# Attention and experts on one core: keys, residual and first tokens are loaded in other places and pieces

## The chip, the cores and the metric

The kernel is one program on one core of a Trainium2 chip. The metric is the device time of one execution in microseconds, the median over runs. Engines are called PE (TensorE), DVE (VectorE), ACT (ScalarE), POOL (GpSimd) and SP (SyncE, which here only issues DMAs).

## The reference

Two layers on `x` (2 x 512 tokens of 1024, float32), the first with a context of 2 x 1024 tokens. The kernel computes all of it with numbers split in a high and a low part.

```
def xattn(latents, context):                      # latents = layernorm(x)
    kv = concatenate([context, latents], axis=1)  # 1536 tokens a batch
    q = rms_norm(heads(latents @ Wq), q_norm_w)   # 32 heads of 128
    k = rms_norm(heads(kv @ Wk), k_norm_w)        # 8 KV heads, 4 query heads each
    v = heads(kv @ Wv)
    return softmax(q @ k.T / sqrt(128)) @ v @ Wo
def ffn(x):                                       # 64 experts of rank 16, the top 16 gated
    G = scatter(softmax(top_k(x @ Wr.T, 16)))
    return 2.0 * sum_k((x @ A[k].T) * G[:, k] @ B[k].T)
x = x + xattn(layernorm(x), ctx)
x = x + ffn(layernorm(x))
```

## The kernel before

Three stages follow each other. `projections` (to 905 us) computes keys, values and queries and stores them in DRAM (`k_s`, `v_s`, `q_s`); `attention` (to about 2370 us) reads them back head by head; `experts` is not touched by the change.

**Projections.** The work is a list `UNITS` of 128 tokens by 512 columns. A unit is 8 rows of 128 inputs, three matmuls each (high x high, high x low, low x high), so 24 matmuls into one of six banks of `ps_u`. The first 12 units are keys of batch 0: units 0 to 7 for the context's tokens, 8 to 11 for the latents. Weights and context tokens come as `ITEMS` of 1 MB: "w" is 4 rows x 512 columns, "c" is 8 rows x 256 tokens. SP loads an item into one of the two places of `stage_a`; ACT copies it to the high part (`split_hi`: `w_hi`, or `arena_a` for tokens), DVE subtracts to the low part (`split_lo`: `w_lo`, `arena_b`). The first `SPECIAL` items are split ahead of the loop over slots and counted by `s_flo`. The latents, 128 tokens a tile, are loaded by `load_rows` into `xt` (a part of `rows`), normed at the slots of `NORM_AT` (L523, L491), transposed by PE behind the units of `SPREAD_AT` (L325, into `ps_x`) and split into `kvx_hi` and `kvx_lo` (L410, L516); units 8 to 11 wait for tiles 0 to 3.

After each unit ACT squares it (L385), DVE sums and scales (L444 to L459), ACT and POOL split it into 16 bits, SP transposes it by DMA and ACT stores it.

**Attention.** Each engine runs the same list of slots, 96 for each KV head: 2 batches (a *half* of 48 slots) x 4 query heads x 12. Every stage of the work has a lag in slots: scores at 12 (L1055, one chunk of 512 keys a slot, three chunks for 128 queries), exponentials at 15 (L1124), the two halves of the probabilities at 16 (L1135 on ACT, L1162 on DVE), their DMA transposes from `rows` into `pt` by SP at 17 and 18 (L926), P.V from 30 on (L1090), the output projection with `wo` from slot 81 on (L1074, added to `acc` at L1196). PE may not write the scores of 128 queries before the exponential of two before is through. `Loads` and `fetch` issue the loads of keys, queries and values:

```
                    if s == start + 2:
                        sp.wait_ge(s_score, tiles(k, start - HALF - 1))
                        loads.key(sp, k, b, 0)
                    if s == start + LAG_S - 1:
                        for c in range(1, NCH):
                            sp.wait_ge(s_score, tiles(k, start - NCH + c - 1))
                            loads.key(sp, k, b, c)
```

`k16` has four places: chunk 0 of either batch has its own, chunks 1 and 2 are shared by both batches, and `chunks` sets the order 1, 2, 0 for the last 128 queries of a half. The residual `x` is loaded into `acc` in one DMA ahead of slot 0 (L973). The largest value of batch 1 goes over DRAM to all partitions: `to_dram` at slot 2, `from_dram` at slot 8 (both SP, the second waits for the first to land), `scales` on DVE at slot 28.

SP issues everything in the order of its program, and one queue holds its loads and transposes.

Of the kernel before, what the change touches and what calls it, by code (L numbers as in the profile page):

```python
# [55 lines left out]
def projections(nc, sems, x, ctx_t, w_kvq, q_norm, k_norm, ident, rows, arena_a, arena_b, loads, s_st, k_s, v_s, q_s,  # L56
# [19 lines left out]
    SPECIAL = 3  # L76
# [3 lines left out]
    with ExitStack() as ctx:  # L80
# [33 lines left out]
        s_flo = sem("a_flo")  # L114
        s_x = [sem("a_x0"), sem("a_x1")]
# [57 lines left out]
        ITEMS = [("w", 0, 0, -1), ("c", 0, 0, -1), ("w", 0, 1, -1), ("c", 0, 1, 0), ("c", 0, 2, 1), ("c", 0, 3, 3),  # L173
# [11 lines left out]
        for i in range(2, len(ITEMS)):  # L185
            LOAD_AT.setdefault(ITEMS[i - 2][3] + 1, []).append(i)

# [14 lines left out]
        def raw_of(i, like):  # L202
            return stage[:, i % 2, :].rearrange("p (j n) -> p j n", j=like.shape[1])
# [4 lines left out]

        def wait_split(eng, i):

            if i < SPECIAL:
                eng.wait_ge(s_flo, 2 * (i + 1))
            else:
                eng.wait_ge(s_lo, LO_PARTS * (i + 1 - SPECIAL))

# [10 lines left out]
        def sync(sp):  # L226
            def load(i):
# [5 lines left out]
                if i >= 2:  # L233
                    wait_split(sp, i - 2)
                sp.dma_start(stage[:, i % 2, :].rearrange("p (j n) -> p j n", j=src.shape[1]),
                             src).then_inc(s_stage[i % 2], 16)
# [5 lines left out]

            load(0)
            load(1)
            for i in LOAD_AT[0]:
                load(i)
                if i == SPECIAL - 1:
                    for tt in range(2):
                        load_rows(tt)
# [39 lines left out]
        def tensor(pe):  # L289
            pe.wait_ge(s_id, 2)  # L290

            def product(u):
                b, kind, c, t, ch = UNITS[u]
                hi, lo, cols = tokens(t)
                for j in range(DC):
                    if u == 0 and j in (0, WROWS // 2, WROWS, WROWS + WROWS // 2):
                        pe.wait_ge(s_flo, {0: 3, WROWS // 2: 4, WROWS: 5, WROWS + WROWS // 2: 6}[j])
                    elif u and u == FIRST[ch] and j % WROWS == 0:
# [5 lines left out]
            for u in range(NU):  # L304
                b, kind, c, t, ch = UNITS[u]
                if kind == "k" and c == 0 and u:
# [23 lines left out]
        def scalar(act):  # L330
# [3 lines left out]
            def split_hi(i):  # L334
                kind, n, p, _ = ITEMS[i]
                hi, lo = split_target(i)
                act.wait_ge(s_stage[i % 2], 16 * (i // 2 + 1))
# [6 lines left out]

            for i in range(SPECIAL):
                split_hi(i)
# [29 lines left out]
            for s in range(NU + LAG_E + 1):  # L376
                early = [i for i in SPLIT_AT.get(s, []) if i < 2 * SPECIAL]
# [41 lines left out]
        def vector(dve):  # L419
            for i in range(SPECIAL):  # L420
# [1173 lines left out]
```

## Time and profile before

| | before |
|---|---|
| median of 3 runs | 2587.26 us (2587.01 to 2592.89) |
| the profiled execution | 2583.99 us |
| its span | 2582.2 us |
| PE, DVE, ACT, POOL busy | 96%, 67%, 52%, 22% |

The span is the time from the first to the last instruction of the profiled execution, which takes 1.8 us more as a whole. A busy share is a mean over stages with different limits; the stages are read one by one.

### The profile page before, as it was taken

What the parts mean: (1) busy time and instruction counts of PE and PEld (TensorE: products, weight loads), DVE (VectorE), ACT (ScalarE), POOL (GpSimd) and SP (SyncE); (2) the same over time, 40 slices, a digit from 0 to 9 for tenths busy, and PEclk for the clock granted to TensorE, in tenths of its full rate; (3) what the DMA queues carried; (4) which work ended last, traced back from release to release, by engine and by line L of the source; (5) the groups of instructions that cost most, each with busy time, mean ns of one, the idle gap of its engine ahead of it and who ended that gap; (6) DMA issues with size and microseconds to landing.
All of it is one profiled execution on the core that took longest, in us unless ns stands there. A gap on an engine that the chain in (4) does not pass through costs nothing. (4 is left out here: it accounts for less than half of the span.)

```text
span 2582.2 us, 31902 instructions
## 1 busy us (share of the span) xinstructions
PE 2488.0 (96%) x10944; PEld 1577.6 (61%) x10944; DVE 1720.5 (67%) x3125; ACT 1353.2 (52%) x1998; POOL 564.3 (22%) x488
## 2 busy tenths in 40 slices
PE   7999999999999968999999999999999999999999
PEld 6888888888888823444444444444444444446777
DVE  6421366535551168888888888888888888884742
ACT  4321254334441167777777777677777777771210
POOL 1210022222220013214214232132132132321421
PEclk9999999999999989999999999999999999999999
DMA  7742499657882289989999999899899999992411
GB/s 219 162 118 82 91 238 225 159 127 163 194 196 66 82 187 206 195 159 199 184 183 187 178 186 193 165 201 191 158 200 186 186 188 177 191 175 61 127 54 37
DMA packets 1169314, 417.92 MB, mean 162 GB/s; under 512 B 1046784, under 2 KB 1125120, under 8 KB 1169152
## 3 DMA queue, kind: packets, MB, share of 16 engines
q1 hardware_dynamic: 1022944, 369.59, 68.3%
q10 hardware_dynamic: 146208, 46.29, 7.2%
q8 instruction: 87, 1.43, 0.2%
q14 instruction: 75, 0.61, 0.1%
HBM read 138.94 MB, written 46.14 MB: 72 GB/s over the span
## 5 line engine op out<-in xcount | busy, mean ns | idle before, releaser
L1162 DVE SCALAR_TENSOR_TENSOR rows<-e,small,rows 128x512 f16<-128x512 f32 (+1 forms) x512 | 592.7, 1158 | 56.0 <-ACT rows L1135 44.2
L1170 DVE TENSOR_REDUCE small<-ps_s 128x1 f32<-128x512 f32 x768 | 523.1, 681 | 57.1 <-PE ps_s L53 53.3
L1124 ACT ACTIVATE e<-ps_s,small 128x1536 f32<-128x1536 f32 x256 | 417.4, 1630 | 266.2 <-DVE small L1201 264.6
L1135 ACT ACTIVATE rows<-e,small 128x512 f16<-128x512 f32 (+1 forms) x512 | 449.9, 925 | 64.2 <-DVE small L1182 53.6
L51 PE MATMUL ps_s<-kq 128*128 128x512 f16 x768 | 293.9, 383 | 39.6 <-ACT e L1124 20.4
L51 PE MATMUL ps_o<-pt,v 128*128 128x512 f16 x768 | 299.2, 390 | 12.1 <-DMA pt<-rows 12.1
L51 PE MATMUL ps_u<-w_hi,kvx_hi 128*128 128x512 f32 x768 | 299.0, 389 | 0.0
L53 PE MATMUL ps_u<-w_hi,kvx_lo 128*128 128x512 f32 x768 | 298.8, 389 | 0.0
L52 PE MATMUL ps_u<-w_lo,kvx_hi 128*128 128x512 f32 x768 | 298.8, 389 | 0.0
L52 PE MATMUL ps_s<-kq 128*128 128x512 f16 x768 | 293.9, 383 | 0.0
L53 PE MATMUL ps_s<-kq 128*128 128x512 f16 x768 | 293.8, 383 | 0.0
L53 PE MATMUL ps_o<-pt,v 128*128 128x512 f16 x768 | 292.4, 381 | 0.0
L52 PE MATMUL ps_o<-pt,v 128*128 128x512 f16 x768 | 292.3, 381 | 0.0
L1074 PE MATMUL ps_m<-wo_hi,arena_b 128*128 128x512 f32 x624 | 268.9, 463 | 10.3 <-DVE acc L1196 8.0
L286 POOL TENSOR_TENSOR rows<-kn,rows 128x512 f16<-128x512 f32 x112 | 135.5, 1209 | 641.2 <-ACT rows L391 641.2
L444 DVE TENSOR_REDUCE ss<-kn 128x4 f32<-128x512 f32 x112 | 76.7, 685 | 214.1 <-ACT kn L385 213.9
L51 PE MATMUL ps_u<-w_hi,arena_a 128*128 128x512 f32 x512 | 204.1, 399 | 14.5 <-DVE arena_b L424 14.5
L385 ACT ACTIVATE kn<-ps_u 128x512 f32<-128x512 f32 x112 | 66.7, 596 | 284.4 <-PE ps_u L53 283.3
L52 PE MATMUL ps_u<-w_lo,arena_a 128*128 128x512 f32 x512 | 203.3, 397 | 0.0
L53 PE MATMUL ps_u<-w_hi,arena_b 128*128 128x512 f32 x512 | 203.2, 397 | 0.0
L51 PEld LDWEIGHTS ps_o<-pt,v 128*128 128x128 f16 x768 | 74.5, 97 | 198.5 <-issue 160.7
L1074 PE MATMUL ps_m<-wo_hi,o_rest 128*128 128x512 f32 x368 | 186.6, 507 | 4.4 <-DVE acc L1196 1.7
(153 smaller groups left out, 3696.5 us busy)
## 6 DMA issues: line engine op xcount, KB each, us to landing
stage_a<-in_w_kvq SPq DMA_DIRECT2D x48, 1024.0 KB, 5.9
q_s<-t ACTq DMA_DIRECT2D x128, 128.0 KB, 4.3
kq<-q_s SPq DMA_DIRECT2D x64, 256.0 KB, 3.3
w_raw<-in_wo SPq DMA_DIRECT2D x64, 256.0 KB, 3.5
k_s<-t ACTq DMA_DIRECT2D x96, 128.0 KB, 2.2
v_s<-e_v ACTq DMA_DIRECT2D x48, 256.0 KB, 2.3
kq<-k_s SPq DMA_DIRECT2D x48, 256.0 KB, 3.9
v_raw<-v_s SPq DMA_DIRECT2D x48, 256.0 KB, 3.5
```

Of the source, the lines that this page charges most:

```text
L51: nc.tensor.matmul(out, w_hi, x_hi, start=start, stop=False)
L52: nc.tensor.matmul(out, w_hi, x_lo, start=False, stop=False)
L53: return nc.tensor.matmul(out, w_lo, x_hi, start=False, stop=stop)
L286: nc.gpsimd.tensor_tensor(n16[:, n % 2, 1, :], kn[:, n % 2, :], n16[:, n % 2, 0, :], ALU.subtract)\
L385: nc.scalar.activation(kn[:, n % 2, :], ps_u[:, s % RU, :], ACT.Square).then_inc(s_sq, 1)
L444: nc.vector.tensor_reduce(ss[:, n % 2, 0, :], kn[:, n % 2, :].rearrange("p (h d) -> p h d", h=HPC), AX.X, ALU.add).then_inc(s_ssum, 1)
L1074: last = nc.tensor.matmul(wo_bank(k, b, u), o_half[:, qs], w_half[:, h, ws], start=z == 0, stop=z == NP - 1)
L1124: nc.scalar.activation(e32[:, t % 2, :, :].rearrange("p c q -> p (c q)"), ps_s[:, t % 2, :, :].rearrange("p c q -> p (c q)"), ACT.Exp, bia ...
L1135: nc.scalar.activation(p16[:, t % 2, 0, part.start * CW:part.stop * CW], e32[:, t % 2, part, :].rearrange("p c q -> p (c q)"), ACT.Copy, s ...
L1162: nc.vector.scalar_tensor_tensor(p16[:, t % 2, 1, part.start * CW:part.stop * CW], e32[:, t % 2, part, :].rearrange("p c q -> p (c q)"), r ...
L1170: nc.vector.reduce_max(mx[:, t % 2, i:i + 1], ps_s[:, t % 2, chunks(t // QT, t % QT)[i], :], AX.X)\
```

## The change

Four things.

1. The items 0 to 2 (w, c, w) become eight loads: two rows of the weights and two of the tokens by turns. The weights' pieces go to both places of `stage_a`, the tokens' pieces to `xt`. Items 0 to 2 are split piece by piece, item 3 in halves with them, and PE works through units 0 and 1 together, two rows of both at a time. The latents' first rows are loaded behind them.
2. `NORM_AT` and `SPREAD_AT` of the first batch's latents move.
3. Keys: six places (`k16` holds batch 0's three chunks and batch 1's first, `k_apart` batch 1's other two), loads at slots 1, 4 and 7 of a half, the order of chunks always 0, 1, 2. `w_raw` and the copy `vx_all` change places in memory.
4. The residual is loaded in eight DMAs, one every fourth slot from 28 on; `from_dram` of batch 1 moves to slot 24 and its `scales` to slot 36.

```
-    SPECIAL = 3
+    SPECIAL = 4
+    FINE = DC // 2
+    N_FINE = 2 * FINE + 2
...
-        NORM_AT = {0: 0, 2: 1, 5: 2, 7: 3, B1 - 6: 4, B1 - 4: 5, B1 + 1: 6, B1 + 3: 7}
-        SPREAD_AT = {2: 0, 4: 1, 7: 2, 9: 3, B1 - 2: 4, B1: 5, B1 + 3: 6, B1 + 5: 7}
+        NORM_AT = {2: 0, 3: 1, 6: 2, 7: 3, B1 - 6: 4, B1 - 4: 5, B1 + 1: 6, B1 + 3: 7}
+        SPREAD_AT = {4: 0, 5: 1, 8: 2, 9: 3, B1 - 2: 4, B1: 5, B1 + 3: 6, B1 + 5: 7}
...
+        def fine(i):
+            if i < 2 * FINE and i % 2 == 0:
+                g = i // 2
+                rws = slice(2 * g, 2 * g + 2)
+                raw = stage[:, g // 2, g % 2 * (PIECE // 2):(g % 2 + 1) * (PIECE // 2)]
+                return raw.rearrange("p (j n) -> p j n", j=2), w_hi[:, 0, rws, :], w_lo[:, 0, rws, :]
+            if i < 2 * FINE:
+                rws = slice(i - 1, i + 1)
+                raw = xt.rearrange("p r (j n) -> p (r j) n", n=CTX_PIECE)
+                return raw[:, rws, :], kvc_hi[:, rws, 0:CTX_PIECE], kvc_lo[:, rws, 0:CTX_PIECE]
+            rws = slice((i - 2 * FINE) * FINE, (i - 2 * FINE + 1) * FINE)
+            hi, lo = split_target(SPECIAL - 1)
+            return raw_of(SPECIAL - 1, hi)[:, rws, :], hi[:, rws, :], lo[:, rws, :]
...
+            for i in range(2 * FINE):
+                rws = slice(i // 2 * 2, i // 2 * 2 + 2)
+                src = ctx_view[:, rws, 0:CTX_PIECE] if i % 2 else w_view[:, rws, COLUMN[0] * CW:(COLUMN[0] + 1) * CW]
+                sp.dma_start(fine(i)[0], src).then_inc(s_raw[i], 16)
+            load(3)
+            load(4)
+            wait_split(sp, 2)
+            load_rows(0)
+            load(5)
+            load_rows(1)
...
-            for u in range(NU):
+            for g in range(FINE):
+                pe.wait_ge(s_flo, 2 * g + 2)
+                for u in range(2):
+                    cols = slice(u * P, (u + 1) * P)
+                    for j in (2 * g, 2 * g + 1):
+                        last = split_matmul(nc, ps_u[:, u, :], kvc_hi[:, j, cols], kvc_lo[:, j, cols],
+                                            w_hi[:, 0, j, :], w_lo[:, 0, j, :], j == 0, j == DC - 1)
+                    if g == FINE - 1:
+                        last.then_inc(s_unit, 1)
+
+            for u in range(2, NU):
...
     def key_place(self, b, c):
-        return b if c == 0 else c + 1
+
+        return self.k_apart[:, :, c - 1, :] if b and c else self.k16[:, :, self.NC if b else c, :]
...
+        ACC_AT = {2 * KT + 4 + 4 * i: i for i in range(NB * QT)}
...
-                    if s == start + 2:
-                        sp.wait_ge(s_score, tiles(k, start - HALF - 1))
-                        loads.key(sp, k, b, 0)
-                    if s == start + LAG_S - 1:
-                        for c in range(1, NCH):
-                            sp.wait_ge(s_score, tiles(k, start - NCH + c - 1))
+                    for c in range(NCH):
+                        if s == start + 1 + 3 * c:
+                            sp.wait_ge(s_score, tiles(k, start - HALF - 1))
                             loads.key(sp, k, b, c)
...
-                if isinstance(k, int) and k == 0 and s == 8:
+                if isinstance(k, int) and k == 0 and s == 2 * KT:
                     spread.from_dram(sp, 1)
+                if isinstance(k, int) and k == 0 and s in ACC_AT:
+                    i = ACC_AT[s]
+                    sp.dma_start(acc[:, i, :], x[i * P:(i + 1) * P, :]).then_inc(s_acc, 16)
...
-            sp.dma_start(acc[:, :, :], x.rearrange("(t p) d -> p t d", p=P)).then_inc(s_acc, 16)
```

The rows of SP's program show the order of issue at three places. The first is the start of the kernel: `stage_a<-in_w_kvq` is a load of weights, `in_ctx_t` of context tokens, `in_x` of latents, and the names behind "waits" are semaphores (`a_flo` counts the first low parts, `a_lo` the later ones). Before:

```order
1 L235 DMA stage_a<-in_w_kvq 128x4x512
2 L235 DMA stage_a<-in_ctx_t 128x8x256
3 L235 DMA stage_a<-in_w_kvq 128x4x512 [waits a_flo]
4 L241 DMA rows<-in_x 128x1024 x2
5 L235 DMA stage_a<-in_ctx_t 128x8x256 [waits a_flo] x2
```

And with the change:

```order
1 L269 DMA stage_a<-in_w_kvq 128x2x512
2 L269 DMA rows<-in_ctx_t 128x2x256
3 L269 DMA stage_a<-in_w_kvq 128x2x512
4 L269 DMA rows<-in_ctx_t 128x2x256
5 L269 DMA stage_a<-in_w_kvq 128x2x512
6 L269 DMA rows<-in_ctx_t 128x2x256
7 L269 DMA stage_a<-in_w_kvq 128x2x512
8 L269 DMA rows<-in_ctx_t 128x2x256
9 L257 DMA stage_a<-in_ctx_t 128x8x256 [waits a_flo] x2
10 L263 DMA rows<-in_x 128x1024 [waits a_flo]
11 L257 DMA stage_a<-in_ctx_t 128x8x256 [waits a_flo]
12 L263 DMA rows<-in_x 128x1024
```

Three loads of 1 MB, the third behind a wait, became eight that wait for nothing, and the latents' rows moved behind the next two pieces of tokens.

The second place is where SP goes over to attention: `acc<-in_x` is the residual, `v_x` the largest values in DRAM and `vx_all` their copy on all partitions, `pt<-rows` the transposes of the probabilities. Before:

```order
178 L973 DMA acc<-in_x 128x8x1024 [waits a_st0,a_kq2,a_st1,a_kq1,a_kq0]
179 L636 DMA v_x<-vx 128x1 [waits v_vx]
180 L640 DMA vx_all<-v_x 128x128 [waits v_down]
181 L926 DMA_TRANSPOSE pt<-rows 128x12x128 [waits b_pv,b_hi]
182 L926 DMA_TRANSPOSE pt<-rows 128x12x128 [waits b_pv,b_lo]
```

With the change:

```order
184 L673 DMA v_x<-vx 128x1 [waits a_st0,a_st1,a_kq2,v_vx,a_kq1,a_kq0]
185 L962 DMA_TRANSPOSE pt<-rows 128x12x128 [waits b_pv,b_hi]
186 L962 DMA_TRANSPOSE pt<-rows 128x12x128 [waits b_pv,b_lo]
187 L962 DMA_TRANSPOSE pt<-rows 128x12x128 [waits b_pv,b_hi]
188 L962 DMA_TRANSPOSE pt<-rows 128x12x128 [waits b_pv,b_lo]
189 L962 DMA_TRANSPOSE pt<-rows 128x12x128 [waits b_pv,b_hi]
190 L677 DMA vx_all<-v_x 128x128 [waits v_down]
191 L962 DMA_TRANSPOSE pt<-rows 128x12x128 [waits b_pv,b_lo]
192 L962 DMA_TRANSPOSE pt<-rows 128x12x128 [waits b_pv,b_hi]
193 L962 DMA_TRANSPOSE pt<-rows 128x12x128 [waits b_pv,b_lo]
194 L990 DMA acc<-in_x 128x1024
195 L748 DMA kq<-q_s 128x2x512 [waits b_score]
```

The residual left the place ahead of `v_x`, and the wait for `v_x` (`v_down`) moved behind five transposes.

The third place is the start of the first half of batch 1, where the keys are loaded (`kq<-k_s`, `k_apart<-k_s`). Before:

```order
205 L697 DMA kq<-k_s 128x2x512 [waits b_score]
206 L926 DMA_TRANSPOSE pt<-rows 128x12x128 [waits b_pv,b_hi]
207 L926 DMA_TRANSPOSE pt<-rows 128x12x128 [waits b_pv,b_lo]
208 L709 DMA kq<-q_s 128x2x512 [waits b_score]
209 L926 DMA_TRANSPOSE pt<-rows 128x12x128 [waits b_pv,b_hi]
210 L703 DMA v_raw<-v_s 128x512 [waits b_vlo]
211 L926 DMA_TRANSPOSE pt<-rows 128x12x128 [waits b_pv,b_lo]
212 L959 DMA w_raw<-in_wo 128x512 [waits b_wlo]
213 L926 DMA_TRANSPOSE pt<-rows 128x12x128 [waits b_pv,b_hi]
214 L926 DMA_TRANSPOSE pt<-rows 128x12x128 [waits b_pv,b_lo]
215 L703 DMA v_raw<-v_s 128x512 [waits b_vlo]
216 L697 DMA kq<-k_s 128x2x512 [waits b_score] x2
```

With the change:

```order
216 L736 DMA kq<-k_s 128x2x512 [waits b_score]
217 L962 DMA_TRANSPOSE pt<-rows 128x12x128 [waits b_pv,b_hi]
218 L962 DMA_TRANSPOSE pt<-rows 128x12x128 [waits b_pv,b_lo]
219 L736 DMA k_apart<-k_s 128x2x512 [waits b_score]
220 L990 DMA acc<-in_x 128x1024
221 L748 DMA kq<-q_s 128x2x512 [waits b_score]
222 L962 DMA_TRANSPOSE pt<-rows 128x12x128 [waits b_pv,b_hi]
223 L742 DMA v_raw<-v_s 128x512 [waits b_vlo]
224 L962 DMA_TRANSPOSE pt<-rows 128x12x128 [waits b_pv,b_lo]
225 L736 DMA k_apart<-k_s 128x2x512 [waits b_score]
```

The second and third load of keys moved from behind six more transposes to behind two and four, with pieces of the residual between them.

## Rows read from the trace of the kernel before

**Rows 1.** Waits of PE over the whole span: total us, times, longest.

```profile
PE ps_s L51 <- ACT e L1124: 20.4, 6, 13.4
PE ps_s L51 <- DMA kq<-k_s: 17.9, 15, 2.8
PE ps_u L51 <- DVE arena_b L424: 14.5, 1, 14.5
PE ps_o L51 <- DMA pt<-rows: 12.1, 6, 2.8
```

**Rows 2.** Windows, one KV head in attention: length, then each engine's busy us.

```profile
1283.00:1466.00 183.00, 178.42 (x793) 88.03 (x792) 157.10 (x283) 130.09 (x183) 46.60 (x42) 1.00 0.94 183
```

**Rows 3.** Timeline of the start: begin, duration, engine, line, what, idle before.

```profile
8.75 2.00 ACT L343 ACTIVATE w_hi<-stage_a 128x1024 fp32r<-128x1024 f32 x2 [5.79 <-DMA stage_a<-in_w_kvq]
...
12.06 2.01 ACT L343 ACTIVATE arena_a<-stage_a 128x1024 fp32r<-128x1024 f32 x2 [1.32 <-DMA stage_a<-in_ctx_t]
...
13.15 2.36 DVE L424 TENSOR_TENSOR arena_b<-stage_a,arena_a 128x1024 fp32r<-128x1024 f32 x2 [0.96 <-ACT arena_a L343]
...
14.53 0.76 PE L51 MATMUL ps_u<-w_hi,arena_a 128*128 128x512 f32 x1 [14.53 <-DVE arena_b L424]
...
15.09 0.63 PE L52 MATMUL ps_u<-w_lo,arena_a 128*128 128x512 f32 x1
...
15.52 0.63 PE L53 MATMUL ps_u<-w_hi,arena_b 128*128 128x512 f32 x1
...
20.07 0.40 PE L52 MATMUL ps_u<-w_lo,arena_a 128*128 128x512 f32 x1
...
20.31 0.40 PE L53 MATMUL ps_u<-w_hi,arena_b 128*128 128x512 f32 x1
```

**Rows 4.** Timeline of SP where attention begins.

```profile
908.01 0.39 SPq L973 DMA_DIRECT2D acc<-in_x  x1
...
925.89 0.32 SPq L640 DMA_DIRECT2D vx_all<-v_x  x1
```

**Rows 5.** Timelines of ACT and DVE in the same stretch.

```profile
915.00 1.63 ACT L1124 ACTIVATE e<-ps_s,small 128x1536 f32<-128x1536 f32 x1 [1.60 <-DVE small L1201]
...
919.59 1.63 ACT L1124 ACTIVATE e<-ps_s,small 128x1536 f32<-128x1536 f32 x1 [0.64 <-DVE small L1201]
...
932.13 1.76 ACT L1135 ACTIVATE rows<-e,small 128x512 f16<-128x512 f32 x2 [10.59 <-DMA pt<-rows]
...
935.14 1.63 ACT L1124 ACTIVATE e<-ps_s,small 128x1536 f32<-128x1536 f32 x1 [1.25 <-DVE small L1201]
...
933.49 0.75 DVE L1162 SCALAR_TENSOR_TENSOR rows<-e,small,rows 128x512 f16<-128x512 f32 x1 [11.17 <-DMA pt<-rows]
```

**Rows 6.** The page's DMA issues: count, size, median us from issue to landing.

```profile
kq<-k_s SPq DMA_DIRECT2D x48, 256.0 KB, 3.9
...
pt<-rows SPq DMA_TRANSPOSE x512, 3.9
...
rows<-in_x SPq DMA_DIRECT2D x8, 512.0 KB, 6.1
```

**Rows 7.** Timeline of PE at a half's start, around one wait for keys.

```profile
1081.98 0.38 PE L53 MATMUL ps_o<-pt,v 128*128 128x512 f16 x1
...
1083.36 0.39 PE L51 MATMUL ps_s<-kq 128*128 128x512 f16 x1 [1.00 <-DMA kq<-k_s]
```

**Rows 8.** Windows with loads alone; the last number is GB/s.

```profile
5.00:10.00 5.00, 0.00 (x0) 0.00 (x0) 0.16 (x1) 1.25 (x2) 0.00 (x0) 1.00 0.98 343
910.00:920.00 10.00, 5.66 (x20) 1.89 (x18) 8.08 (x15) 7.24 (x11) 7.11 (x7) 0.85 1.02 403
```

**Rows 9.** Timeline behind unit 9: transposes of latents and their low part.

```profile
75.36 1.03 PE L325 MATMUL ps_x<-ident,rows 128*128 128x128 f32 x8
...
78.06 1.28 DVE L516 TENSOR_TENSOR kvx_lo<-ps_x,kvx_hi 128x512 fp32r<-128x512 f32 x2
```

**Rows 10.** Waits of PE from 1100 to 2375 us.

```profile
PE ps_o L51 <- DMA pt<-rows: 0.2, 1, 0.2
```

More of the change, by code:

```diff
@@ L114, in projections @@
         s_flo = sem("a_flo")
+        s_raw = [sem(f"a_raw{i}") for i in range(2 * FINE)]
         s_x = [sem("a_x0"), sem("a_x1")]
@@ L184, in projections @@
         LOAD_AT = {}
-        for i in range(2, len(ITEMS)):
+        for i in range(6, len(ITEMS)):
             LOAD_AT.setdefault(ITEMS[i - 2][3] + 1, []).append(i)
@@ L241, in load_rows @@
                 sp.dma_start(xt[:, tt % 2, :], x[tt * P:(tt + 1) * P, :]).then_inc(s_x[tt % 2], 16)
[L243 to L249, printed above, removed]
+            ctx_view = ctx_t[0].rearrange("(j p) t -> p j t", p=P)
+            for i in range(2 * FINE):
[8 more added lines that the diff above has]
+            load_rows(1)
             for s in range(1, NU + 1):
@@ L343, in split_hi @@
                     nc.scalar.activation(hi[:, rws, :], raw_of(i, hi)[:, rws, :], ACT.Copy).then_inc(s_hi, 1)
-            for i in range(SPECIAL):
-                split_hi(i)
+            for i in range(N_FINE):
+                raw, hi, lo = fine(i)
+                if i < 2 * FINE:
+                    act.wait_ge(s_raw[i], 16)
+                else:
+                    act.wait_ge(s_stage[0], 16)
+                nc.scalar.activation(hi, raw, ACT.Copy).then_inc(s_hi, 1)
             def place_free(o):
@@ L376, in scalar @@
             for s in range(NU + LAG_E + 1):
-                early = [i for i in SPLIT_AT.get(s, []) if i < 2 * SPECIAL]
+                early = [i for i in SPLIT_AT.get(s, []) if i < SPECIAL + 2]
                 for i in early:
@@ L492, in vector @@
                                             ln_r[:, tt % 2, 1:2], ALU.subtract, ALU.mult).then_inc(s_xn, 1)
-                early = [i for i in SPLIT_AT.get(s, []) if i < 2 * SPECIAL]
+                early = [i for i in SPLIT_AT.get(s, []) if i < SPECIAL + 2]
                 for i in early:
@@ L685, in __init__ @@
         self.o_first = take(arena_b, 2 * SQ).rearrange("p (h q) -> p h q", h=2)
+        self.k_apart = None
         self.k_s, self.v_s, self.q_s = k_s, v_s, q_s
@@ L719, in first, with attention @@
             self.value(eng, 0, 0, m)
-def attention(nc, sems, stores, banks, small, score_scale, spread, e32, loads, wo, x, wr_t, acc, ident, p16, stage, hgw, norm, s_wr):
+def attention(nc, sems, stores, banks, small, score_scale, spread, e32, w_raw, loads, wo, x, wr_t, acc, ident, p16, stage, hgw, norm, s_wr):
     NCH = SK // CW
@@ L765, in attention @@
         o_rest = sb("o_rest", [P, NB * GRP - 2, SQ], F32R)
-        w_raw = sb("w_raw", [P, CW])[:, :]
+        loads.k_apart = sb("k_apart", [P, 2, NCH - 1, CW], F16)
+        spread.all[1] = sb("vx_all1", [P, P])[:, :]
         oraw = sb("oraw", [P, SQ])[:, :]
@@ L836, in splits @@
             return k * (2 * GRP) + (2 * GRP + i + 1)
-        def chunks(n, i):
-            return (1, 2, 0) if n % GRP == GRP - 1 and i == QT - 1 else (0, 1, 2)
         def at(k, s, lag, step=KT):
@@ L1174, in run @@
                 for s in slots(k):
-                    if k == 0 and s == 2 * KT + 4:
+                    if k == 0 and s == 3 * KT:
                         spread.scales(dve, 1)
@@ L1528, in cross_attention_and_experts @@
         spread = Spread(nc, outer, 2.0 ** -15)
-        spread.all[1] = vx_all[:, :]
         loads = Loads(nc, outer, kq16, v16, v_raw, arena_b, k_s, v_s, q_s)
@@ L1538, in cross_attention_and_experts @@
             s_wr = ctx.enter_context(nc.semaphore("c_wr"))
-            second = attention(nc, outer, stores, banks, small, score_scale, spread, e32, loads, wo, x_rows, wr_t, acc, ident, p16,
+            second = attention(nc, outer, stores, banks, small, score_scale, spread, e32, w_raw, loads, wo, x_rows, wr_t, acc, ident, p16,
                                stage, hgw, norm, s_wr)
```

51 lines of the change are left out of this document (24 added, 27 removed).

## The prediction

> **What bounds the kernel now.** I first read who waits for whom on TensorE. Over the whole span it waits for little, and three of the four largest sums are at places that the change touches: 20.4 us for the exponentials, 13.4 of them at once, 17.9 us in 15 waits for keys (`kq<-k_s`), and 14.5 us before the very first matmul. The fourth, 12.1 us for transposed probabilities, is touched only from the side [rows 1]. Then the windows: in a stretch of 183 us inside attention PE is busy for 178, DVE for 157 and ACT for 130, so TensorE sets the pace there and its waits are time [rows 2]. Then the timelines of the three places.
>
> At the start TensorE waits for two splits. The first weights (1 MB) let ACT start at 8.75, the first tokens (1 MB) land at 12.06, and the split of the tokens' first half ends at 13.15 + 1.2 = 14.4; the first matmul starts at 14.53. The first matmuls stand 0.43 us apart, later ones 0.23, and that goes with any start [rows 3].
>
> Where attention begins, SP issues the whole residual (4 MB, L973) at 908.01. The 0.5 KB store of the values' maxima (`v_x`) is queued behind it; SP waits at L640 for it to land, goes on at 925.89, and all transposes of probabilities come after that in SP's order [rows 4]. So ACT, which starts an exponential every 4.6 us (915.00, 919.59), stands for 10.59 us until 932.13, and the exponential after it starts at 935.14 where 924.2 was due: 10.9 us late [rows 5]. TensorE's 13.4 us are the same stall. In this stretch softmax on ACT and DVE is the bound: only scores, and then P.V, are on TensorE.
>
> At each half (one batch of one KV head, 48 slots) the keys of chunks 1 and 2 are issued at slot 11 and wanted at slots 13 and 14, since the two batches share their place. They take 3.9 us to land [rows 6]. The longest of the 15 waits is 2.8 us [rows 1].
>
> **The change part by part.** The sum is made against the profiled execution, 2583.99 us (span 2582.2 and 1.8 around it). That lies 3.3 us under the median of the runs, 2587.26, so the sum's result is set 3.3 higher at the end.
>
> Start: weights and tokens come in eight loads, in pairs of two rows (0.52 and 0.26 MB), and TensorE works through units 0 and 1 together, group by group. The queue moves 343 GB/s once it runs [rows 8]. The first weights land 0.52 MB / 343 = 1.5 us earlier, at 7.2; the first tokens stand behind 0.79 MB and not 2.10, so 1.31 / 343 = 3.8 us earlier, at 8.2. ACT splits them by 8.2 and 8.8 (1.0 and half of that), DVE from 8.3 to 9.5 and to 10.1 (1.2 and 0.6), TensorE starts at 10.3: 4.2 us earlier. Each further group needs 2.3 us of transfer, 1.5 of ACT and 1.8 of DVE, and TensorE takes 12 x 0.43 = 5.1 us for the first and 2.8 for each other, so no group is late. The bounds: 2.6 if the first piece lands no earlier than the whole did (8.7), 6 if the first half megabyte also ramps faster. Unit 2 needs the next tokens at 10.3 + 5.1 + 36 x 0.23 = 23.7. They are queued behind 3.15 MB: 12.0 + 2.1 / 343 = 18.1, and 3.4 of splits give 21.5. That is in time, by 2 us. **-4.2.**
>
> Latents: the norms of tiles 0 to 2 and their spreads come later, tiles 2 and 3 behind units 8 and 9 (7 and 9 before), wanted by units 10 and 11. A spread's split is finished at 78.06 + 1.28 = 79.34, 4.0 us after the transposes began at 75.36 [rows 9], and a unit is 24 x 0.23 = 5.5, so there are 1.5 us of margin. But tile 3's rows are now asked for after a 1 MB piece of weights, one unit after tile 2's; such rows take 6.1 us [rows 6], and DVE, which works in order, stands for them. The transposes of tile 3 wait for tile 2's split, queued behind on DVE. By my chain of units (unit 7 ends at 59.7, rows at 66, splits of tile 2 at 72.3, unit 9 ends at 71.7) TensorE waits about half a microsecond. Bounds 0 and 3. **+0.5.**
>
> Residual: without the 4 MB in front, the store of `v_x` lands in a few us and its read is at slot 24, behind five transposes. The transposes start when the first probabilities are there, and the 10.9 us by which the exponential was late go. The softmax pace (4.6 us for three slots) then holds, so TensorE gains no more than ACT lost, not its 13.4. Bounds 10 and 11. **-10.9.**
>
> The same bytes come back as eight 0.5 MB loads at slots 28 to 56. Alone they moved at 403 GB/s [rows 8], so 1.3 us each, 10.5 in all, on the queue that feeds the transposes, in a stretch where two of those leave in every 4.6 us. When the stall ended, ACT went on at 932.13 with the first transpose landed and DVE at 933.49 with the next [rows 5]: a transpose lands every 1.4 us when several are queued, 2.8 of 4.6 us, which leaves 1.8 for 1.0 of residual. Only what stands right before the last transposes of a head (V follows three slots later) shows. Bounds 0 (all fits) and 10.5 (all is added); I take one piece's length, near the lower end because the room is there. **+1.5.**
>
> Keys: batch 1's chunks 1 and 2 get their own place (`k_apart`), all loads are issued at slots 1, 4 and 7 of a half, whose old contents were last read a half ago, and the order of chunks is always 0, 1, 2. Chunk 2 then has 7 slots, some 13 us, to land in 3.9. The 17.9 us of waits go. The idle time begins at a matmul's end, while in the stream the next one starts 0.22 us after the last start: from 1081.98 to 1083.36 it is 1.38 us for a shown wait of 1.00, so 0.16 more is lost each time, 15 x 0.16 = 2.4 [rows 7]. The first, longest one lies in the stretch bound by softmax, where a stall of scores delays the next exponential as well. Bounds 14 (a quarter comes back as other waits) and 21. **-20.3.**
>
> Removing the special order and moving `w_raw` and the copy of the maxima to other addresses issues nothing and is costed at nothing; DVE's five small operations for the scale move from slot 28 to 36 and cost the same there.
>
> Sum: -4.2 + 0.5 - 10.9 + 1.5 - 20.3 = -33.4. Against the profiled time that is 2550.6, against the median **2554**.
>
> The Trainium skill (DMA: Bandwidth & Descriptors, Bandwidth) speaks against two parts: it says to batch transfers to 1 MiB or more, since each has a fixed cost of some 2 us. Here two loads of 1 MB in flight landed 3.3 us apart, which is their bytes at 343 GB/s and little more, so the fixed part overlaps; by the rule read strictly, the start would lose what the second rival below loses.
>
> **The rivals.**
> - *The residual's pieces cost their full length.* If the transposes already fill the DMA engines (their busy share is 0.94 even where softmax is slower [rows 2]), 9 us more: 2563. Against it: the 1.4 us spacing after the stall.
> - *Each piece pays its own latency.* 0.26 MB of keys take 3.9 us, of which 0.8 are bytes, so 3.1 each. Eight in turn and 9.2 of bytes end at 34.7; with splits and the last group TensorE is through at 40 instead of 28.0 now: 16 us lost against the forecast, 2570. Against it: the 3.3 us above.
> - *Softmax takes over at the halves.* If ACT and DVE, not TensorE, set the pace there, the keys' waits were slack and 17 us of gain are not there: 2571. Against it: DVE 157 and ACT 130 of 183 us.
> - *The keys now delay the transposes* (the other side). A key load at slot 1 stands ahead of the transposes of slots 2 and 3, which V wants at slot 6. TensorE issues 793 matmuls in 183 us, 8 to a slot, so three slots are 5.5 us; a transpose lands in 3.9, and after the start of attention TensorE waited for one for 0.2 us in all [rows 2, 6, 10]. If a transpose had to wait until the key load is fully landed it would take 7.8, and each of 15 halves would pay 2.3: 34 us, no change. It decides at 2.7 us a half; from there on the kernel is slower than before by over 0.3%: some 2600. Against it: today a key load stands in the same place at slot 2 and costs nothing.
>
> **How the numbers follow.** A measurement of this kernel can tell about 0.3%, 7.8 us, from no change. Likeliest case 0.71, 2554 with a range of its own of 2547 to 2561 (the bounds of start, latents and keys, half of the residual's); residual in full 0.12, 2563; softmax takes over 0.07, 2571; pieces' latency 0.04, 2570; keys delay transposes 0.06, half of it within 0.3% and half slower. Range 2546 to 2564: it holds the first two cases and leaves out the rest. Faster 0.94, same 0.03, slower 0.03.
>
> **What would show it.** First matmul near 10.3 us; a wait of TensorE on `kvx` or `ps_x` around 66 to 73 us of 0 to 3 us. No stall of over 3 us on `e` near 915, the first transpose of probabilities issued near 909, and exponentials 4.6 us apart from the second on. TensorE's sum for `kq<-k_s` near 0 and its sum for `pt<-rows` under 15 us. The prediction is wrong if `pt<-rows` grows by more than 5 us, if a new wait appears at each half, or if TensorE's first matmul is later than 12.

## Result and profile after

| | before | changed |
|---|---|---|
| median of the runs on the first chip | 2587.14 us (4 runs) | 2565.14 us (2563.51 to 2567.47, 4 runs) |
| ratio, 95% interval | | 0.9913, 0.9894 to 0.9932 |
| median on another chip | 2584.58 us (7 runs) | 2561.56 us (2558.68 to 2564.63, 4 runs) |
| ratio, 95% interval | | 0.9908, 0.9894 to 0.9923 |
| span of the profiled execution | 2582.2 us | 2565.7 us; on the other chip 2556.9 us |

The kernel is faster by 22 to 23 us where 33 were forecast; the first median lies just outside the range, 11 us over the forecast, the one on the other chip inside it, 7.6 over.

TensorE's waits over the span, to be held against [rows 1]: total us, times, longest.

```profile
PE ps_o L51 <- DMA pt<-rows: 20.4, 8, 5.6
PE ps_s L51 <- ACT e L1159: 13.3, 7, 3.5
PE ps_u L51 <- DVE arena_b L462: 10.8, 1, 10.8
PE ps_m L1109 <- DVE acc L1231: 10.0, 32, 2.0
PE ps_x L359 <- DVE kvx_lo L553: 0.8, 1, 0.8
```

The 17.9 us for keys are gone, the longest wait for an exponential fell from 13.4 to 3.5, the first matmul comes 3.8 us earlier, and the wait for transposed probabilities (`pt<-rows`) rose from 12.1 to 20.4 (18.4 on the other chip), by more than the 5 us that the prediction named as a sign of being wrong.

The start, answering [rows 3]: begin, duration, engine, line, what, idle before.

```profile
3.24 2.05 SPq L269 DMA_DIRECT2D stage_a<-in_w_kvq  x1
...
6.59 1.06 ACT L385 ACTIVATE w_hi<-stage_a 128x1024 fp32r<-128x1024 f32 x1 [3.63 <-DMA stage_a<-in_w_kvq]
...
9.26 0.63 ACT L385 ACTIVATE arena_a<-rows 128x512 fp32r<-128x512 f32 x1 [1.62 <-DMA rows<-in_ctx_t]
...
10.76 0.76 PE L51 MATMUL ps_u<-w_hi,arena_a 128*128 128x512 f32 x1 [10.76 <-DVE arena_b L462]
```

The weights landed at 6.6 (forecast 7.2), the tokens at 9.26 (8.2). The gap between the two is 2.7 us where the tokens' bytes are 0.8 at 343 GB/s. It is not the same in every program: see the start in the experiments.

The latents' third and fourth tile, answering [rows 9].

```profile
67.40 1.29 DVE L561 BATCH_NORM_STATS2 ln_st_a<-rows 128x6 f32<-128x512 f32 x2 [2.40 <-DMA rows<-in_x]
...
72.09 1.28 DVE L553 TENSOR_TENSOR kvx_lo<-ps_x,kvx_hi 128x512 fp32r<-128x512 f32 x2
...
72.91 1.16 PE L359 MATMUL ps_x<-ident,rows 128*128 128x128 f32 x8 [0.83 <-DVE kvx_lo L553]
```

The start of attention on SP, answering [rows 4], and on ACT, answering [rows 5].

```profile
905.77 0.33 SPq L673 DMA_DIRECT2D v_x<-vx  x1
911.19 11.43 SPq L962 DMA_TRANSPOSE pt<-rows  x5
922.67 1.03 SPq L677 DMA_DIRECT2D vx_all<-v_x  x1
```

```profile
912.71 1.63 ACT L1159 ACTIVATE e<-ps_s,small 128x1536 f32<-128x1536 f32 x1 [1.63 <-DVE small L1236]
917.30 1.63 ACT L1159 ACTIVATE e<-ps_s,small 128x1536 f32<-128x1536 f32 x1 [0.64 <-DVE small L1236]
921.89 1.63 ACT L1159 ACTIVATE e<-ps_s,small 128x1536 f32<-128x1536 f32 x1 [0.64 <-DVE small L1236]
```

Exponentials are 4.59 us apart from the second on, as forecast; the fourth starts at 921.89 and not at 935.14. But from the first P.V on TensorE waits for transposes:

```profile
932.01 0.58 PE L51 MATMUL ps_o<-pt,v 128*128 128x512 f16 x1 [2.28 <-DMA pt<-rows]
...
953.90 0.58 PE L51 MATMUL ps_o<-pt,v 128*128 128x512 f16 x1 [3.53 <-DMA pt<-rows]
...
976.06 0.58 PE L51 MATMUL ps_o<-pt,v 128*128 128x512 f16 x1 [3.99 <-DMA pt<-rows]
...
1002.15 0.59 PE L51 MATMUL ps_o<-pt,v 128*128 128x512 f16 x1 [5.58 <-DMA pt<-rows]
```

A window over this stretch of 60 us shows the load on the DMA engines: length, then busy us of PE, PEld, DVE, ACT, POOL, the granted clock, the busy share of the DMA engines, GB/s. Before:

```profile
950.00:1010.00 60.00, 50.30 (x216) 21.59 (x215) 50.48 (x95) 47.07 (x66) 11.51 (x11) 0.94 1.00 204
```

Changed, and changed in its execution on the other chip:

```profile
950.00:1010.00 60.00, 43.91 (x172) 17.89 (x171) 41.68 (x79) 39.64 (x56) 14.95 (x15) 0.83 1.07 233
```

```profile
950.00:1010.00 60.00, 46.82 (x193) 19.84 (x194) 45.83 (x86) 42.06 (x59) 20.28 (x18) 0.89 1.09 237
```

Before the change the DMA engines were busy for the whole of this stretch already. With the change the traffic is 233 and 237 GB/s, and TensorE, DVE and ACT all do less in the same 60 us.

**Where the time went, step by step.** Both kernels have 256 exponentials of 128 x 1536, one for each pair of a head and 128 queries, so the start of the n-th one, changed minus before, is a clock along the kernel. Before, the 1st starts at 909.46, the 4th at 935.14, the 17th at 1000.76, the 19th at 1011.24 and the last at 2319.26.

| step, us | forecast | first execution | other chip |
|---|---|---|---|
| to the 1st (start and latents) | -3.7 | -2.3 | -3.8 |
| 1st to 4th (the stall) | -10.9 | -10.9 | -10.9 |
| 4th to 17th (residual's pieces, first wait for keys) | -1.5 | +6.5 | +4.7 |
| 17th to 19th (no term of the forecast) | 0 | +3.7 | +2.1 |
| 19th to last (14 further waits for keys) | -17.3 | -15.8 | -17.4 |
| from there to the end (unchanged code) | 0 | +2.3 | 0 |
| span | -33.4 | -16.5 | -25.3 |

The forecast's keys (-20.3) are split here: 2.8 + 0.16 = 3.0 for the first, longest wait, the rest for the others. Before, that wait ended at 997.63, ahead of the 17th exponential (1000.76), the first of batch 1, so its gain belongs to the step from the 4th to the 17th:

```profile
997.63 0.39 PE L51 MATMUL ps_s<-kq 128*128 128x512 f16 x1 [2.83 <-DMA kq<-k_s]
```

### The profile page after: what moved, and what is told of

Read it like the earlier page. It is cut to its first block and busy times, and to the rows that moved or that the text cites. A ratio compares the mean times of both kernels' runs of the same rounds, so it can differ in the third digit from the quotient of the medians.

```text
span 2565.7 us, 31919 instructions
## 1 busy us (share of the span) xinstructions
PE 2491.7 (97%) x10944; PEld 1581.7 (62%) x10944; DVE 1716.0 (67%) x3127; ACT 1354.2 (53%) x2000; POOL 567.3 (22%) x488
## 5 line engine op out<-in xcount | busy, mean ns | idle before, releaser
L51 PE MATMUL ps_o<-pt,v 128*128 128x512 f16 x768 | 300.1, 391 | 20.4 <-DMA pt<-rows 20.4
L51 PE MATMUL ps_s<-kq 128*128 128x512 f16 x512 | 196.3, 383 | 14.6 <-ACT e L1159 13.3
L52 PE MATMUL ps_s<-kq 128*128 128x512 f16 x512 | 196.3, 383 | 0.0
L53 PE MATMUL ps_s<-kq 128*128 128x512 f16 x512 | 196.3, 383 | 0.0
```

What stands on the lines that cost most here:

```text
L51: nc.tensor.matmul(out, w_hi, x_hi, start=start, stop=False)
L52: nc.tensor.matmul(out, w_hi, x_lo, start=False, stop=False)
L53: return nc.tensor.matmul(out, w_lo, x_hi, start=False, stop=stop)
```

## The experiments

The theory was that the residual's bytes, in a stretch where the DMA engines have no room, take most of the stall's gain back. The rivals: it is not the bytes but the way they are issued; it is the keys, whose loads now stand ahead of transposes; or the stall's gain is lost whatever is done, since softmax sets the pace there. Each block of runs shared its runs of the kernel before, whose medians are given.

**The residual, first block** (before 2585.11). `no_residual` loads none: `acc` is set to 0, so `x` is missing in its output.

```
-                if isinstance(k, int) and k == 0 and s in ACC_AT:
-                    i = ACC_AT[s]
-                    sp.dma_start(acc[:, i, :], x[i * P:(i + 1) * P, :]).then_inc(s_acc, 16)
...
+                nc.gpsimd.memset(acc[:, i, :], 0.0).then_inc(s_acc, 1)
```

> The changed kernel, but the residual is never loaded: GpSimd sets acc to zero, so the output lacks the input x. Theory (the eight 0.5 MB pieces fill the DMA engines beside the transposes and give back 9 to 10 us of the 11 won at the start of attention): the exponential of the nineteenth tile (1008.2 us with the change) starts about 9 us earlier, TensorE's waits for transposed probabilities fall from 20.4 to under 13, and the time falls by 9 to 10 us, to about 2556. Rival (the early loads of keys, values and wo jam the queue, the residual's pieces only happen to lie there): the gain is under 3 us and the waits for probabilities stay above 16.

Measured: 2557.49 (2557.32 to 2558.03), ratio 0.9891 (0.9876 to 0.9907). The 19th exponential starts 7.8 us earlier. The waits for transposed probabilities fell only to 17.6, where under 13 was expected: most of their growth from 12.1 is not of the residual, and their sum is no measure of what it costs.

`late_residual` loads batch 0's four pieces at slots 70, 76, 82 and 88 of the first KV head and batch 1's at 3, 9, 15 and 21 of the second, each with its own semaphore.

```
-        ACC_AT = {2 * KT + 4 + 4 * i: i for i in range(NB * QT)}
+        ACC_AT = {(i // QT, (70 if i < QT else 3) + 6 * (i % QT)): i for i in range(NB * QT)}
```

> The changed kernel with the same eight pieces later: four at slots 70, 76, 82 and 88 of the first KV head, four at slots 3, 9, 15 and 21 of the second, each with a semaphore of its own, ahead of its first use. Theory (what costs is that they lie in the stretch where softmax and the transposes set the pace): 7 to 9 us less than with the change, about 2557. Rival (the bytes cost DMA time wherever they lie, since the DMA share is 0.94 all through attention): within 3 us of the changed kernel, 2562 to 2568.

Measured: 2558.27 (2554.02 to 2559.90), ratio 0.9891 (0.9874 to 0.9909).

`behind_vx` puts all 4 MB into one load right behind the store of `v_x`, and no pieces:

```
                     spread.to_dram(sp, 1)
+                    sp.dma_start(acc[:, :, :], x.rearrange("(t p) d -> p t d", p=P)).then_inc(s_acc, 16)
```

> The changed kernel, but the residual is one load of 4 MB again, right behind the store of v_x at slot 2, so nothing of SP waits for it; only the first transposes queue behind it (4 MB at 403 GB/s is 10.4 us, from about 906 to 917, the first transpose is issued at 911). Theory: the stall before was SP's wait for v_x, not the 4 MB as such; the first probabilities come 2 to 4 us late once and nothing is given back later: 5 to 8 us less than the changed kernel, about 2558. Rival (4 MB ahead of the transposes is the stall, whoever waits): a stall of 8 us or more at the third tile and a time of 2565 or more.

Measured: 2565.61 (2562.98 to 2568.83), ratio 0.9923 (0.9905 to 0.9941).

`two_places` loads batch 0's 2 MB there and batch 1's in four late pieces.

> The changed kernel with the first batch's residual (2 MB) in one load right behind the store of v_x, the second batch's in four pieces at slots 3, 9, 15 and 21 of the second KV head. 2 MB at 403 GB/s end before the first transpose is issued, the late pieces lie where TensorE sets the pace. Theory: the whole give-back goes, 9 to 10 us less than the changed kernel, about 2555, and the exponentials run at 4.6 us from the start. Rival (bytes cost wherever they lie): 2562 or more.

Measured: 2561.46 (2558.77 to 2564.19), ratio 0.9907 (0.9887 to 0.9928).

Without any residual the kernel is as fast by medians as with all of it late, within 1 us. The late pieces are not free for that: the tables further down show what they cost. In one load behind `v_x` the same bytes bring most of the stall back, 8.6 of 10.9 us from the 1st to the 4th exponential, for the transposes now and not for `v_x`; 2558 was expected, and the rival held. TensorE's waits of that kernel:

```profile
PE ps_o L51 <- DMA pt<-rows: 17.7, 10, 4.0
PE ps_s L51 <- ACT e L1157: 17.6, 7, 11.0
```

So with the stall and no pieces the kernel takes about as long as with the pieces and no stall: where all of the load stays near the start of attention, about the same time is paid, at once or bit by bit. Half of the bytes there (`two_places`, where no stall was expected and 2555) costs half of it by medians, with a stall of 3.2 us.

**One part at a time, second block** (before 2585.54, 23 runs). `keys_alone`, `residual_alone` and `start_alone` apply one part of the change each to the kernel before; `keys_old_slots` is the changed kernel with its new places for keys, but its loads at the old slots:

```
-                        if s == start + 1 + 3 * c:
+                        if s == start + (LAG_S - 1 if c else 2):
```

> The kernel before with the keys' part alone (six places, loads at slots 1, 4 and 7, order 0, 1, 2). Theory (the waits for keys were TensorE's own and most of them is won, less some 2 us that come back as waits for probabilities): 15 to 19 us less than before, about 2569 to 2571, no wait for kq<-k_s. Rival (softmax or the transposes take over at the halves, and the change's gain came from elsewhere): under 8 us less.

Measured: 2566.31 (2564.67 to 2568.36), ratio 0.9926 (0.9912 to 0.9941).

> The kernel before with the residual's part alone (eight pieces from slot 28 on, v_x read at slot 24). Theory: 11 us won at the third tile and most of it given back by the twentieth, so 1 to 5 us less than before. Rival (the give-back needs the new key loads, which lie among the pieces): 8 to 11 us less than before.

Measured: 2583.33 (2577.52 to 2584.16), ratio 0.9987 (0.9978 to 0.9996).

> The kernel before with the start's part alone (eight loads by turns, units 0 and 1 together, the latents' norms later). Theory: first matmul at 10.8 for 14.5, half a microsecond more at the lower clock and 0.8 us of wait for the latents' tile, so 2 to 3 us less than before. Rival (a later start of the latents costs more than the start wins): no gain or slower.

Measured: 2584.06 (2580.35 to 2585.63), ratio 0.9991 (0.9982 to 1.0): less than the 2 to 3 us expected, and at the edge of no change.

> The changed kernel with the new places for keys, but loads issued at the old slots (2, and 11 for two). Theory (two loads at slot 11 are too late for slots 13 and 14 whatever they overwrite): TensorE waits again about 1 us at each half, and the time is 10 to 17 us more than with the change. Rival (the late place came from sharing: with places of their own the loads at slot 11 are not held by the last scores and land in time): within 3 us of the changed kernel. For the first half of batch 1 it also shows whether the give-back shrinks when keys are not loaded among the residual's pieces.

Measured: 2579.65 (2575.55 to 2584.71), ratio 0.9979 (0.9968 to 0.9990).

By medians the parts are -19.2 (keys), -2.2 (residual) and -1.5 (start), -22.9 in sum, and the whole is -22.0 and -23.0: the parts add up, within their intervals. The residual's part, forecast at -10.9 + 1.5 = -9.4, is where most is missing. The waits of the keys' part alone:

```profile
PE ps_s L51 <- ACT e L1123: 18.3, 6, 11.0
PE ps_o L51 <- DMA pt<-rows: 15.5, 9, 3.8
PE ps_u L51 <- DVE arena_b L424: 14.6, 1, 14.6
```

There is no wait for keys in it. With the new places and the old slots they are back, so it is the earlier issue that gains; with the old places the loads had to wait for the last scores of the half before:

```profile
PE ps_s L51 <- DMA k_apart<-k_s: 13.4, 8, 4.5
...
PE ps_s L51 <- DMA kq<-k_s: 6.8, 7, 1.5
```

**The start.** In the eleven traces of kernels with the new start the fifth of the eight small loads at the start took SP either 2.05 to 2.31 us to issue, with the first matmul at 10.75 to 10.93, or 0.95 to 1.27, with the first matmul at 9.34 to 9.41. The first group is the changed kernel (both executions), `no_residual`, `two_places`, `keys_old_slots` and `late_keys_early`, the second `behind_vx`, `half_late`, `late_residual` (both) and `start_alone`. At the first exponential the first group is 2.3 to 3.8 us ahead of before, the second 4.0 to 5.2. The code of the start is the same in all, and a kernel profiled twice, on two chips, fell in the same group; why is open. So up to 1.4 us between kernels of different groups are not of their edits.

**Dose, repeat and the first keys, third block** (before 2584.58, 7 runs). The changed kernel again, as `after_again`:

> The changed kernel itself, as the measure for the others of this call, and to see whether the extra 2.3 us that its first profiled execution showed in the experts (where the change has nothing) is of the change. Theory (the clock there differs from run to run): the last stage takes as long as before's within 1 us in most executions, and the median is 2563 to 2566. Rival (something of the change lasts into the experts): the exponential of t255 stands 18.8 us earlier again and the end only 16.5.

Measured: 2561.56 (2558.68 to 2564.63), ratio 0.9908 (0.9894 to 0.9923), under the 2563 to 2566 expected; the last stage took as long as before's.

`half_late` leaves four pieces in the stretch, every eighth slot from 28 on, and has four late:

```
+        ACC_AT = {(i // QT, 2 * KT + 4 + 8 * i if i < QT else 3 + 6 * (i % QT)): i for i in range(NB * QT)}
```

> Four of the residual's eight pieces stay in the stretch bound by softmax (every eighth slot from 28 on), four go behind TensorE's work of the second half. Theory (the bytes in that stretch cost their time on the DMA engines, about 1 us for each 0.5 MB): half of the 7 us between the changed kernel and the one with all pieces late, so 2561.5, and the 18th pair's exponential about 7 us earlier than before. Rival (the pieces only cost where two of them and other loads come close together): nothing is lost with double the distance, 2558.5. Rival (any load there costs the same, however few): 2565.

Measured: 2559.92 (2557.19 to 2562.34), ratio 0.9902 (0.9887 to 0.9916).

All pieces late once more:

> All eight pieces late, again, beside the changed kernel on the same chip: 2558 and 7 us below it if the first comparison over two calls holds; under 3 us below it if that was the difference of two chips.

Measured: 2558.68 (2555.99 to 2562.36), ratio 0.9898 (0.9883 to 0.9913).

`late_keys_early` has all pieces late and the first head's keys of batch 1 at slots 24, 30 and 36:

```
-                        if s == start + 1 + 3 * c:
-                            sp.wait_ge(s_score, tiles(k, start - HALF - 1))
+                        if s == (24 + 6 * c if first and b else start + 1 + 3 * c):
+                            if not (first and b):
+                                sp.wait_ge(s_score, tiles(k, start - HALF - 1))
```

> All pieces late, and the first head's keys of batch 1 loaded at slots 24, 30 and 36 in place of 49, 52 and 55, so that none of them stands ahead of the transposes at the turn of the batches. Theory (the 3 us that even the kernel without any residual loses between the exponentials of the 16th and the 18th pair are those three loads and the values behind them): about 3 us less than with the pieces alone late, 2555, and that step under 1 us. Rival (the step is TensorE's own, where P.V sets in with the scores of the next batch): no change, 2558, and the step stays 3 us. Rival (the loads only cost elsewhere what they save here): the step moves to the exponentials around the 10th pair, 2558.

Measured: 2558.07 (2555.06 to 2560.45), ratio 0.9891 (0.9874 to 0.9907).

The medians order the doses as the theory does, 2561.6, 2559.9, 2558.7 for eight, four and no pieces in the stretch, but their ranges overlap. They say 3 us for moving the eight pieces on one chip, against 7 from comparing two, and up to 1.4 of it are of the start. The steps between exponentials tell more, since they leave the rest of the kernel out (us against before, from the profiled execution of each):

| kernel | pieces in the stretch | late | keys' first loads | 4th to 17th | 17th to 19th | 19th to 65th |
|---|---|---|---|---|---|---|
| changed, first and again | 8 | 0 | early | +6.5, +4.7 | +3.7, +2.1 | -3.6, -3.9 |
| residual alone | 8 | 0 | old | +6.0 | +0.1 | +1.2 |
| keys at old slots | 8 | 0 | old | +7.2 | -0.2 | -0.2 |
| half late | 4 | 4 | early | +2.1 | +3.7 | -2.9 |
| all late, first and again | 0 | 8 | early | +0.2, +0.3 | +3.0, +2.9 | -1.4, -1.4 |
| no residual | 0 | 0 | early | +0.3 | +3.2 | -4.2 |
| keys alone | 0 | 0 | early | -1.9 | +2.2 | -4.2 |
| late, keys early | 0 | 8 | moved away | +0.8 | +0.5 | -1.5 |
| start alone | 0 | 0 | old | +1.8 | -0.6 | -1.7 |
| all behind `v_x` | 0, but one load ahead | 0 | early | +0.5 | +1.3 | -3.0 |
| two places | 0, but half ahead | 4 | early | +0.5 | +2.5 | -2.5 |

Three costs come apart. With eight pieces the step from the 4th to the 17th exponential is 4.7 to 7.2 us, with four 2.1, with none between -1.9 and +1.8. Of the kernels without the stall and with early keys, those with eight pieces there take 4.4 to 6.3 us more for it than those with none. The same stretch of the two, changed again and then no residual (numbers in the order of the windows above):

```profile
920.40:990.70 70.30, 55.70 (x226) 23.04 (x225) 54.61 (x111) 49.87 (x69) 5.41 (x4) 0.90 1.11 236
920.80:986.70 65.90, 54.67 (x223) 22.68 (x224) 56.42 (x110) 49.85 (x69) 6.05 (x5) 0.90 0.93 186
```

That is 16.6 MB against 12.3, the residual's 4.2 and little else. At 403 GB/s these would need 10.4 us; the DMA engines take up part of them by running fuller, and 4.4 us are paid. TensorE's waits for transposes are 10.0 and 8.1 in these windows; DVE's grow more, for scores and for transposes that have to free `rows`. Changed again, then no residual:

```profile
DVE small L1205 <- PE ps_s L53: 7.9, 6, 2.8
DVE rows L1197 <- DMA pt<-rows: 2.7, 1, 2.7
DVE small L1204 <- PE ps_s L53: 3.5, 4, 1.5
DVE rows L1196 <- DMA pt<-rows: 1.1, 1, 1.1
```

The second cost is that of the late pieces. From the 19th exponential to the 65th, kernels with early keys are 3.0 to 4.2 us faster than before without late pieces, 2.5 and 2.9 with four, 1.4 to 1.5 with eight: eight late pieces cost 1.5 to 2.8 us. No residual, then all late again, windows and TensorE's waits from 1010 to 1110:

```profile
1010.00:1110.00 100.00, 95.97 (x422) 46.67 (x420) 85.71 (x154) 72.12 (x101) 26.27 (x24) 0.98 0.97 187
1010.00:1110.00 100.00, 93.86 (x413) 46.29 (x412) 83.38 (x152) 70.04 (x101) 26.56 (x24) 0.98 1.06 221
```

```profile
PE ps_o L51 <- DMA pt<-rows: 3.0, 1, 3.0
PE ps_o L51 <- DMA pt<-rows: 5.8, 3, 3.4
```

The medians hide part of it, since `late_residual` is of the group with the earlier first matmul and `no_residual` is not.

The third cost is that of the keys. The loads of keys at slots 1, 4 and 7 of the first half of batch 1 go with a step of 1.3 to 3.7 us in the seven kernels that have them there (nine executions), with or without a residual; in the four that have them elsewhere it is under 1 us. It is seen at one matmul. All pieces late, keys at the change's slots (the execution on the other chip):

```profile
993.13 0.58 PE L51 MATMUL ps_o<-pt,v 128*128 128x512 f16 x1 [4.48 <-DMA pt<-rows]
```

Keys moved away:

```profile
992.89 0.38 PE L51 MATMUL ps_o<-pt,v 128*128 128x512 f16 x1 [2.91 <-DMA pt<-rows]
```

The windows of the same two kernels, beside the rows of the result:

```profile
950.00:1010.00 60.00, 51.82 (x211) 21.83 (x211) 49.42 (x91) 44.41 (x61) 20.00 (x18) 0.89 1.01 208
```

```profile
950.00:1010.00 60.00, 51.86 (x213) 21.72 (x213) 53.22 (x94) 45.93 (x63) 20.62 (x18) 0.91 1.02 204
```

With the pieces gone traffic is back at 204 to 208 GB/s, and DVE is busy for 49.4 and 53.2 us of 60, where the two executions of the changed kernel have 41.7 and 45.8. (TensorE's 51.8 are no such measure: without any residual it is busy for 48.2 us of this window.) Of the 2.4 us that moving the first keys saves from the 17th to the 19th exponential, 0.5 come back in the step before, and the medians show 0.6, inside their ranges, where 3 were expected; since `late_keys_early` is of the group with the later first matmul, up to 1.4 more may be hidden. Whether it pays is open. The version with late pieces is 26 to 27 us faster than the kernel before. Against the changed one it is 2.9 us ahead on one chip, inside the ranges, and 6.9 between two chips.

**The last step.** The first execution lost 2.3 us behind the last exponential, where the code is the same. The repeat did not. Windows from 2351 to 2540 us, before, changed, and changed again:

```profile
2351.00:2540.00 189.00, 181.40 (x804) 142.04 (x803) 102.91 (x171) 34.09 (x58) 57.77 (x32) 1.00 0.26 78
```

```profile
2351.00:2540.00 189.00, 181.74 (x785) 141.70 (x784) 90.17 (x152) 31.54 (x52) 57.91 (x32) 0.98 0.27 82
```

```profile
2351.00:2540.00 189.00, 183.93 (x807) 144.07 (x806) 93.48 (x151) 30.88 (x51) 57.97 (x32) 1.00 0.27 85
```

The granted clock in this window, the third number from the end of a row, was 0.98 in the first execution and 1.00 in the other two. Over all kernels, the executions with 0.98 there took 0.9 to 4.0 us more than before behind the last exponential (eight), the one with 0.99 took 3.6 more, and those with 1.00 between 1.7 less and 1.6 more (four beside before). So the 2.3 us go with the clock, not with the change, as the repeat shows; the two groups overlap a little.

## Why the prediction was wrong

**Start, -4.2 and +0.5: right in mechanism, a little large.** First matmul 10.76, forecast 10.3, with 14 matmuls 0.43 us apart where 12 were assumed. The latents' wait was 0.83 at the forecast place. At the first exponential 2.3 to 5.2 us were gained in all kernels that have this part, in the two groups told above; by medians the part alone gives 1.5.

**Stall, -10.9: right**, to 0.1 us, in both executions. But 1.8 and 2.0 us come back from the 4th exponential to the 9th, where P.V sets in; so do 1.1 to 2.3 in every other kernel that lost the whole stall, with pieces or without, and 1.4 in `start_alone`, which kept it. No term of the forecast had this, and why is open.

**Residual's pieces, +1.5: this step failed.** The term took one piece's length for all eight; the runs put it at 4.4 to 6.3 us, against the same kernels without pieces there. The bounds 0 to 10.5 held it. The first rival ("the residual's pieces cost their full length", 2563, 0.12) had the place and the cause, but its 10.5 us were not measured either; that its time lies between the two medians is in part luck, since the first half of batch 1 fell short as well. The choice near the lower end rested on two transposes that landed 1.4 us apart after a stall: a burst into engines that had just been idle. Windows of before on both sides of the stall's end show it:

```profile
926.00:929.00 3.00, 0.00 (x0) 0.00 (x0) 0.00 (x0) 0.00 (x0) 0.00 (x0) 0.72 0.02 5
929.00:932.00 3.00, 0.00 (x0) 0.00 (x0) 0.00 (x0) 0.00 (x0) 0.00 (x0) 0.50 1.01 204
```

Transposes alone, from 929 on, fill the engines at 204 GB/s. One is 0.39 MB, so 1.9 us of the engines and not 1.4; two in every 4.6 us leave 0.7 us and not 1.8, less than the 1.0 us of residual, and values, queries and `wo` want their share too. The full length is not paid all the same, since transposes and loads together moved 236 GB/s. The other row to read was the busy share of the DMA engines in the very stretch into which the pieces were moved; before the change it was 1.00 at 204 GB/s, in the window shown above. A share of 0.94, in another stretch, had been read already [rows 2] and put down to the rival. The Trainium skill (DMA: Bandwidth & Descriptors, Latency and other measured facts) gives DMA transposes an effective 261 GB/s, measured on one kernel with a non-contiguous middle dimension. The traces show less here: 204 GB/s for transposes alone and in this mix of transposes and loads, 237 with the pieces, against 403 for loads alone [rows 8].

**Keys, -20.3: right for 14 of the 15 waits, wrong for the first.** From the 19th exponential on, -15.8 and -17.4 were measured, -17.3 forecast. That this is so close is in part luck: kernels that keep the old keys differ from before by -1.7 to +2.3 us there. The first and longest wait (3.0 with its slack) was counted as gain as well. `keys_alone` shows -1.9 for it up to the 17th exponential and gives +2.2 back by the 19th; the kernels without stall and pieces have +0.2 to +0.3 and then +2.9 to +3.2. Moving the three loads away takes 1.9 us off these two steps together. What it takes off is the last rival's mechanism (a key load ahead of transposes), at one half and not at all of them. The prediction's argument against that rival, 0.2 us of waits for transposes in the rest of attention, left out just this first half: it was read from 1100 us on [rows 10].

So on the other chip, where the start and the end came out as forecast, the miss in the span is 8.1 us, and all of it lies between the 4th and the 19th exponential: +6.8 measured, -1.5 forecast. Of this the pieces took 3.3, the difference from `no_residual` (+3.5), where 1.5 was forecast, and the first loads of keys 1.9, where nothing was. That leaves 4.6 us of the miss: some 2 stand ahead of the 9th exponential, and the rest is open. In the first execution the miss is 16.9: 11.7 in the same place, 1.4 of the start, 1.5 of the later keys and 2.3 of the clock in the last stage.

The rivals "each piece pays its own latency" and "softmax takes over at the halves" did not happen: no later group at the start waited as long as a latency, and the keys' part alone gave 19.2 us.

## What to carry to other kernels

Before work is moved into a stretch, read the resource it needs in that stretch, not in a neighbour: where the DMA busy share was near 1.00, about half of the length of the bytes put there was paid by what waits for a transfer. A stall removed by spreading its cause over the stretch behind it was only half removed; a few dozen slots later, where TensorE set the pace, the same bytes cost less, 1.5 to 2.8 us, but they were not free. Two medians that agree can hide a cost in one stretch behind a gain in another: the steps between repeated instructions tell them apart. A bound checked "from here on" says nothing of the place left out, and the first instance of a repeated wait deserves its own term.

## What the runs showed of the hardware

- DMA transposes alone moved 204 GB/s at a busy share of 1.01, half of the 403 of loads. Loads and transposes together moved 204 GB/s at a busy share of 1.00 and 237 at 1.09; the share goes over 1, so 1.00 is no wall. Eight loads of 0.5 MB put beside the transposes cost 4.4 to 6.3 us where softmax is the bound, and 1.5 to 2.8 us where TensorE sets the pace.
- The granted clock over a whole span went from 0.992 to 0.995 between executions of the same kernel, and time with it: of the kernel with late pieces, 2554.02 us at 0.995 and 2559.90 at 0.992 on one chip, 2555.99 at 0.995 and 2562.36 at 0.992 on the other. That scatter is as large as the effects of single edits here.
- The issue of the fifth of the small loads at the start took SP 2.05 to 2.31 us in six traces and 0.95 to 1.27 in five. In the six the first tokens (0.26 MB) landed 2.3 to 2.8 us behind the first weights, in the five 1.5 to 1.8. Why is open.
